# Score products of a local attention on 64 array rows each, in two steps of four heads

## The chip, the cores and the metric

The kernel runs on one core of one Trainium2 chip. Five engines work from queues of their own and meet at semaphores: TensorE (PE, with its weight loads as PEld), VectorE (DVE), ScalarE (ACT), GpSimd (POOL), and SyncE (SP), which starts the DMAs. The metric is the device time of one execution in microseconds (us).

## What is computed

The input is 8 batches of 1024 tokens of width 256. The program has two parts. The first is a modulated LayerNorm and a 16-head attention, which the change doesn't touch. The second is a block of two layers over the result. Cut to what matters, a layer is:

```
q, k, v = split(shift_token(x) @ wqkv)        # 8 heads of 64
q, k = rotary(l2norm(q) * qs), rotary(l2norm(k) * ks)
sim  = 8 * q @ k.T       # a window of 128 queries against its own and the previous 128 keys
attn = softmax(mask(sim))
x = x + (attn @ v) @ wo
h = layernorm(shift_token(x)) * g + b
x = x + (a * gelu(g_)) @ w2 + b2              # a, g_ = split(h @ w1 + b1)
```

## The kernel before

The second part works on two streams at once, `X` and `Y`, which are two batches (`S[0]` and `S[1]`, tiles with the suffixes `_s0` and `_s1`). Each stream has four PSUM banks, from `bk` on (0 and 4). A loop (`windows`) runs over the 8 windows of 128 tokens of a batch and over 4 pairs of batches: 32 windows. In each window both layers `l` = 0 and 1 are done, each in one call of `half`. There are 64 such half windows; in one, X and Y both do a layer's work, with Y about half of a layer behind.

`half` holds TensorE's order, written out by hand as a string of steps. The letter X or Y names the stream; what follows names the step, which the PE block's `blk` carries out:

- `w2` (line 721): the second product of the feed-forward, 6 products, the last on 42 rows only, since 682 hidden columns are cut in 128s
- `uT` (L737): transposes of the layer's input; `q01`, `q0a`, `q0b`, `q2a`, `q2b` (L746): the products for Q, K and V
- `t` (L758): transposes of Q (into bank `bk`) and K (into bank `bk` + 1)
- `s0` to `s3` (L769): the scores, two heads in each step
- `p` (L777, L785): transposes of the softmax's result, then the product with V, in which even heads write partitions 0 to 63 and odd heads 64 to 127
- `woa`, `wob` (L794), `sh` (L800: the shift by one token), `h` (L805: transposes of LayerNorm's result `hl`), `w1a`, `w1b` (L814)

For the scores ScalarE (step `B`, L901) copies the transposed Q out of PSUM into `qz`, a tile with 128 rows for each of 8 heads. Rows 0 to 63 of an even head and 64 to 127 of an odd one are written, and the others hold zeros that GpSimd wrote once (L1563). K is kept as `kT`, two heads in 128 rows (DVE, L1259). So each head's product runs over all 128 rows, and the zeros take the neighbour's K out. Head h goes into bank h // 2, the even head in its first half.

VectorE has an order of its own (`turn`). It reads the scores from PSUM, one instruction for a head (L1270: scale, mask and maximum), in the steps `B2`, `B2a`, `B2b`, `B2c` of two heads. Around them for the other stream stand: `C1`, `C2` (residual and LayerNorm statistics, L1289 to L1306), `C3` (`hl`, L1310), `D1` (`hlT`, L1315), `D2` (the gated product, L1326, which `w2` needs), `F` (the residual after `w2`, L1206) and `U` (`uT`, L1231). A waiting instruction holds up all that is behind it on its engine. ScalarE takes the exponential (L909), GpSimd the reciprocal roots (L1523, L1543).

An f32 product is one MATMUL in the program, and appears in the trace as two passes with a weight load each. Counts in the trace are therefore twice those in the program's order.

Of the kernel before, what the change touches and what calls it, by code (L numbers as in the profile page):

```python
# [25 lines left out]
P = 128  # L26
# [40 lines left out]
def build(nc, x, Wa, ba, We, be, Wi, Wo, Wv, Wout, Wout_sw, head_vec, sgn, wqkv, q_scale, k_scale,  # L67
# [7 lines left out]
    with ctx:  # L75
# [73 lines left out]
        with ExitStack() as scope:  # L149
# [14 lines left out]
                qz=tmp(f"qz_s{s}", [P, LH, P]),  # L164
# [77 lines left out]
        for s in range(2):  # L242
            S[s].update({"s_" + n: sem(f"s{s}_{n}") for n in (
                "mask_in ln0_ag ln0_rs ln0 uT_ps carry uT qkv sq vev ssum "
                "rn rope kn qkT_ps qz kT s_ps sm exp rz pn pT_ps pT o_ps oT kvprev "
                "wo_ps u1 sh_ps sh ub ln_ag ln_rs hl hl_ps hlT g_ps gelu act w2_ps u2 "
                "oo out").split()})
        X, Y = S

        def half(l, it, do, prev=True):  # L250

            before = (1 - l, it - 1 if l == 0 else it)
            for step in ("Xw2 Ys2 XuT Ys3 Xq01 Yp Xq2a Ywoa Ywob Xt Ysh Xq2b Xs0 Xs1 Xs2 Yh Xs3 Yw1a Yw1b "
                         "Xp | Yw2 Xwoa YuT Xwob Yq0a Xsh Yq0b Yq2a Xh Yq2b Xw1a Yt Xw1b Ys0 Ys1").split():
                if step == "|":  # L260
# [258 lines left out]
        def _(pe):  # L519
# [205 lines left out]
            def blk(name, w, l, it, prev=True):  # L725
# [36 lines left out]
                elif name in ("s0", "s1", "s2", "s3"):  # L762
# [69 lines left out]
            for name in ("s2", "s3", "p", "woa", "wob", "sh", "h", "w1a", "w1b"):  # L832
# [5 lines left out]
        def _(act):  # L838
# [48 lines left out]
            def blk(name, w, l, it):  # L887
# [67 lines left out]
            act.wait_ge(s_zero, 9)  # L955
# [12 lines left out]
        def _(dve):  # L968
# [248 lines left out]
            def blk(name, w, l, t, it, prev=True):  # L1217
# [43 lines left out]
                elif name in ("B2", "B2a", "B2b", "B2c"):  # L1261
# [4 lines left out]
                    for h in {"B2": range(0, 2), "B2a": range(2, 4), "B2b": range(4, 6), "B2c": range(6, 8)}[name]:  # L1266
                        if h % 2 == 0:
                            dve.wait_ge(w["s_s_ps"], n * (LH // 2) + h // 2 + 1)
                            dve.nop(nofuse=True)
                        ins = dve.tensor_tensor_reduce(out=w["big"][:, h, :],  # L1270
                                                       in0=psum[:, bk + h // 2, (h % 2) * 2 * P:(h % 2 + 1) * 2 * P],
# [110 lines left out]
            dve.wait_ge(s_zero, 9)  # L1382
# [30 lines left out]
        def _(gp):  # L1413
# [147 lines left out]
            zeros = [w["qz"][:] for w in S] + [zero[:]] + [z for w in S for z in (w["kT"][:, :, :, 0:P], w["v"][:, :, 0, :], w["crow"][:])]  # L1561
# [66 lines left out]
```

## Time and profile before

| | us |
|---|---|
| median of 3 runs | 6025.16 |
| lowest and highest | 6024.61, 6032.83 |
| the profiled execution, from its first to its last instruction | 6027.8 |
| the second part in it, from about 2590 us on | 3440 |

A row of the timeline gives the start, the duration from the first start to the last modelled end, the engine, line, operation and tiles, the number of instructions merged, and in brackets the idle time before it and what ended it. Ends of matmuls are modelled and overlap the next start: a pass of 256 columns has a mean of 391 ns while the next starts 216 ns behind it. So a TensorE that is shown busy is not shown full.

### The profile page before, as it was taken

How to read it: one execution, taken by the hardware profiler on the slowest of the kernel's cores; microseconds unless marked ns; L12 is line 12 of the kernel's file. 1: busy time of each engine (PE TensorE's matmuls, PEld its weight loads, DVE VectorE, ACT ScalarE, POOL GpSimd, SP SyncE). 2: the span in 40 equal slices, each digit the busy share in tenths (PEclk: the TensorE clock that was granted, in tenths of full speed). 3: DMA queues.
4: the chain of work that ended last, by engine and by line, in shares of the span. 5: the costliest groups of instructions: out<-in, count | busy, mean ns of one | idle time of the engine just before them, and what ended most of it. 6: DMA issues, size and time to landing. Idle time of an engine off the chain costs nothing.

```text
span 6027.8 us, 93748 instructions
## 1 busy us (share of the span) xinstructions
PE 5630.7 (93%) x29772; PEld 3135.8 (52%) x29772; DVE 4292.4 (71%) x11183; ACT 2725.3 (45%) x5409; POOL 1024.0 (17%) x1341
## 2 busy tenths in 40 slices
PE   4999999999989898979999999999999999999998
PEld 1232323232322222257767677777677776777776
DVE  5776766767667676657777777777777777777776
ACT  0434444443535353534444444445444444544444
POOL 1010101010101010022222222222222222222221
PEclk7999999999999999989999999999999999999999
DMA  4322213121221313010000000000000000000000
GB/s 114 76 43 46 43 33 56 26 57 32 49 40 42 47 34 54 12 35 7 8 7 6 26 11 9 7 6 10 26 9 8 6 10 22 14 7 8 7 6 8
DMA packets 163936, 161.02 MB, mean 27 GB/s; under 512 B 26100, under 2 KB 155976, under 8 KB 163408
## 3 DMA queue, kind: packets, MB, share of 16 engines
q1 hardware_dynamic: 163536, 156.42, 12.4%
q8 instruction: 162, 2.65, 0.2%
q14 instruction: 238, 1.95, 0.1%
HBM read 111.48 MB, written 44.09 MB: 26 GB/s over the span
## 4 chain that ended last, share of the span: by engine, by line
PE 77%; DVE 13%; issue 5%; DMA 2%; SPq 1%; POOL 1%; ACT 1%; DVEq 0%; POOLq 0%; ACTq 0%
PE psum L614 15%; PE psum L814 12%; PE psum L746 9%; PE psum L583 8%; PE psum L603 7%; PE psum L721 5%; PE psum L785 4%; PE psum L794 4%; PE psum L777 3%; PE psum L769 3%; DVE mx L1074 3%; PE psum L758 2%; DVE big_s L1270 2%; PE psum L552 2%; DMA stack<-parts_d 1%
## 5 line engine op out<-in xcount | busy, mean ns | idle before, releaser
L1074 DVE TENSOR_REDUCE mx<-psum 128x1 f32<-128x512 f32 x2048 | 1358.3, 689 | 583.5 <-PE psum L583 577.8
L868 ACT ACTIVATE pr<-psum 128x1024 f32<-128x1024 f32 x1024 | 999.4, 1021 | 1343.8 <-PE psum L603 1343.7
L614 PE MATMUL psum<-pr,vg 128*32 128x512 f32 x4096 | 989.6, 607 | 0.4 <-ACT pr L868 0.4
L583 PE MATMUL psum<-stack 96*128 96x512 bf16 x2048 | 823.9, 406 | 106.4 <-DMA stack<-parts_d 54.4
L814 PE MATMUL psum<-hlT_s,w_sb 128*128 128x128 f32 (+1 forms) x6144 | 787.9, 281 | 24.2 <-DVE hlT_s L1315 21.8
L909 ACT ACTIVATE big_s<-big_s,mxl_s 128x256 f32<-128x256 f32 x1024 | 507.5, 496 | 658.0 <-DVE mxl_s L1278 658.0
L814 PEld LDWEIGHTS psum<-hlT_s,w_sb 128*128 128x128 f32 (+1 forms) x6144 | 693.6, 180 | 158.3 <-ACT hlT_s L924 55.4
L583 PEld LDWEIGHTS psum<-stack 96*128 96x128 bf16 x2048 | 198.0, 97 | 1085.2 <-DVE mx L1074 930.0
L746 PE MATMUL psum<-wqkv_sb,uT_s 128*128 128x512 f32 x1536 | 747.6, 610 | 1.0 <-DVE uT_s L1231 1.0
L603 PE MATMUL psum<-stack 99*128 99x512 bf16 x2048 | 623.2, 387 | 19.8 <-issue 18.5
L769 PE MATMUL psum<-kT_s,qz_s 128*128 128x256 f32 x2048 | 518.6, 392 | 0.0
L1270 DVE CUSTOM_DVE_ANT_0 big_s<-psum,mask_s,rn_s 128x256 f32<-128x256 f32 x1024 | 436.9, 475 | 11.2 <-PE psum L769 5.6
L769 PEld LDWEIGHTS psum<-kT_s,qz_s 128*128 128x128 f32 x2048 | 368.4, 192 | 112.9 <-ACT qz_s L901 48.8
L1523 POOL TENSOR_TENSOR rn_s<-ss_s,neghalf 128x8 f32<-128x8 f32 x256 | 420.1, 1657 | 19.0
L721 PE MATMUL psum<-w_sb,pT_s 128*128 128x256 f32 (+1 forms) x1536 | 391.6, 397 | 6.6 <-issue 4.8
L891 ACT ACTIVATE pT_s<-psum 128x1024 f32<-128x1024 f32 x128 | 131.2, 1025 | 567.4 <-PE psum L746 565.8
L746 PEld LDWEIGHTS psum<-wqkv_sb,uT_s 128*128 128x128 f32 x1536 | 264.8, 192 | 229.8 <-issue 198.3
L603 PEld LDWEIGHTS psum<-stack 99*128 99x128 bf16 x2048 | 196.2, 99 | 283.0 <-issue 70.5
L1285 DVE TENSOR_SCALAR big_s<-big_s,rz_s 128x256 f32<-128x256 f32 x1024 | 315.4, 350 | 18.2
L721 PEld LDWEIGHTS psum<-w_sb,pT_s 128*128 128x128 f32 (+1 forms) x1536 | 271.7, 190 | 101.2 <-issue 59.4
L1485 POOL TENSOR_TENSOR vg<-hn,zt 128x512 f32<-128x512 f32 x32 | 33.9, 1058 | 1627.4 <-PE psum L614 1118.4
L1326 DVE SCALAR_TENSOR_TENSOR pT_s<-psum,b_sb,pT_s 128x128 f32<-128x128 f32 (+1 forms) x768 | 209.1, 341 | 124.4 <-ACT pT_s L932 115.5
(166 smaller groups left out, 6764.5 us busy)
## 6 DMA issues: line engine op xcount, KB each, us to landing
stack<-parts_d SPq DMA_DIRECT2D x384, 128.0 KB, 6.4
parts_d<-parts SPq DMA_DIRECT2D x64, 384.0 KB, 2.5
hn<-in_x SPq DMA_DIRECT2D x8, 1024.0 KB, 9.2
xr<-in_x SPq DMA_DIRECT2D x8, 1024.0 KB, 5.7
x_d<-xr SPq DMA_DIRECT2D x8, 1024.0 KB, 4.4
tab<-tab_d SPq DMA_DIRECT2D x32, 256.0 KB, 2.6
mask_s<-in_mask SPq DMA_DIRECT2D x64, 128.0 KB, 2.3
out_x<-o_s SPq DMA_DIRECT2D x64, 128.0 KB, 1.7
```

Source lines behind the costliest of these rows:

```text
L583: pe.matmul(psum[:, 6 + kh, :], stack[0:KS, g % 2, 0, u % 2, h, a * P:(a + 1) * P], stack[0:KS, g % 2, 1, kh, h, :], start=True, stop=True ...
L603: mm = pe.matmul(psum[:, h, :], stack[0:KS + PART, (u // 2) % 2, 1, kc // 4, h, (kc % 4) * P:(kc % 4 + 1) * P], stack[0:KS + PART, (u // 2 ...
L614: mm = pe.matmul(psum[h * VW:(h + 1) * VW, 4 + u % 2, :], vg[:, (u // 2) % 2, kc, h, :], pr[:, e % 2, h, :], start=(kc == 0), stop=(kc == ...
L721: mm = pe.matmul(psum[:, bk, 0:D], hid[0:rows, cc, :], w2_sb[0:rows, l, cc, :], start=(cc == 0), stop=(cc == FC - 1))
L746: mm = pe.matmul(psum[:, bk + m, :], w["uT"][:, l, k * (P + 1):k * (P + 1) + P], wqkv_sb[:, l, k, m * INNER:(m + 1) * INNER], start=(k == ...
L769: mm = pe.matmul(psum[:, bk + h // 2, (h % 2) * 2 * P:(h % 2 + 1) * 2 * P], w["qz"][:, h, :], w["kT"][:, l, h // 2, :], start=True, stop=True)
L814: mm = pe.matmul(psum[0:rows, bk + 1 + m // 4, (m % 4) * P:(m % 4 + 1) * P], w1_sb[:, l, k, col:col + rows], w["hlT"][:, k, :], start=(k = ...
L868: act.activation(pr[:, e % 2, 2 * pair:2 * pair + 2, :], psum[:, 2 * pair:2 * pair + 2, :], ACT.Exp, scale=DH ** -0.5).then_inc(s_exp, 1)
L909: ins = act.activation(w["big"][:, h, :], w["big"][:, h, :], ACT.Exp, bias=w["mx"][:, h:h + 1], accum_out=w["z"][:, h:h + 1])
L1074: dve.tensor_reduce(mx[:, u % 2, m, kh:kh + 1], psum[:, 6 + kh, :], AX.X, ALU.max).then_inc(s_max, 1)
L1270: ins = dve.tensor_tensor_reduce(out=w["big"][:, h, :], in0=psum[:, bk + h // 2, (h % 2) * 2 * P:(h % 2 + 1) * 2 * P], in1=w["mask"][:], s ...
L1523: gp.tensor_tensor(w["rn"][:, half_h], w["ss"][:, half_h], neghalf[:, 0:LH], ALU.pow).then_inc(w["s_rn"], 1)
```

## The change

A head's score product now takes only its own 64 rows of both operands. `qz` becomes `qT`, 4 x 128 columns, filled by one ACTIVATE over 128 partitions. Even heads write banks 0 and 2 of the stream, odd heads banks 1 and 3 (`score_place`). The four steps of two heads become two of four, `sa` and `sb`; TensorE's order, VectorE's waits and the counts of semaphores follow, and two buffers need no zeros.

```
-            for step in ("Xw2 Ys2 XuT Ys3 Xq01 Yp Xq2a Ywoa Ywob Xt Ysh Xq2b Xs0 Xs1 Xs2 Yh Xs3 Yw1a Yw1b "
-                         "Xp | Yw2 Xwoa YuT Xwob Yq0a Xsh Yq0b Yq2a Xh Yq2b Xw1a Yt Xw1b Ys0 Ys1").split():
+            for step in ("Xw2 Ysb XuT Xq01 Yp Xq2a Ywoa Ywob Xt Ysh Xq2b Xsa Xsb Yh Yw1a Yw1b "
+                         "Xp | Yw2 Xwoa YuT Xwob Yq0a Xsh Yq0b Yq2a Xh Yq2b Xw1a Yt Xw1b Ysa").split():
...
+        def score_place(h):
+            return h // 4 * 2 + h % 2, h // 2 % 2 * 2 * P, slice(h % 2 * LD, (h % 2 + 1) * LD)
...
-                    if name == "s0":
-                        pe.wait_ge(w["s_qz"], n + 1)
+                    if name == "sa":
+                        pe.wait_ge(w["s_qT"], n + 1)
                         pe.wait_ge(w["s_kT"], n + 1)
-                    if name == "s2":
+                    else:
                         pe.wait_ge(w["s_vev"], n + 1)
-                    for h in (2 * int(name[1]), 2 * int(name[1]) + 1):
-                        mm = pe.matmul(psum[:, bk + h // 2, (h % 2) * 2 * P:(h % 2 + 1) * 2 * P], w["qz"][:, h, :],
-                                       w["kT"][:, l, h // 2, :], start=True, stop=True)
+                    for h in range(0, 4) if name == "sa" else range(4, 8):
+                        bank, col, rows = score_place(h)
+                        mm = pe.matmul(psum[:, bk + bank, col:col + 2 * P], w["qT"][rows, h // 2, :],
+                                       w["kT"][rows, l, h // 2, :], start=True, stop=True)
                     mm.then_inc(w["s_s_ps"], 1)
...
-                    for hh in range(2):
-                        ins = act.activation(w["qz"][hh * LD:(hh + 1) * LD, hh:LH:2, :],
-                                             psum[hh * LD:(hh + 1) * LD, bk, :].rearrange("p (m q) -> p m q", q=P),
-                                             ACT.Copy)
-                    ins.then_inc(w["s_qz"], 1)
+                    act.activation(w["qT"][:], psum[:, bk, :].rearrange("p (m q) -> p m q", q=P), ACT.Copy) \
+                        .then_inc(w["s_qT"], 1)
...
-                        if h % 2 == 0:
-                            dve.wait_ge(w["s_s_ps"], n * (LH // 2) + h // 2 + 1)
+                        if h % 4 == 0:
+                            dve.wait_ge(w["s_s_ps"], n * 2 + h // 4 + 1)
```

TensorE's order where a half window ends and the next begins, before. `_s0` is stream X, `_s1` is Y, `w2_sb` and `w1_sb` are weights:

```order
L814 MATMUL psum<-hlT_s0,w1_sb 42x128 x2
L769 MATMUL psum<-kT_s1,qz_s1 128x256 x4
L718 ISA
L721 MATMUL psum<-w2_sb,pT_s0 128x256 x6
L769 MATMUL psum<-kT_s1,qz_s1 128x256 x2
L733 ISA
L737 MATMUL psum<-ident,u0_s0 128x128 x2
L769 MATMUL psum<-kT_s1,qz_s1 128x256 x2
L741 REGISTER_ALU
L746 MATMUL psum<-wqkv_sb,uT_s0 128x512 x4
```

The same place after the change (the lines are three to five higher):

```order
L819 MATMUL psum<-hlT_s0,w1_sb 42x128 x2
L774 MATMUL psum<-kT_s1,qT_s1 128x256 x4
L721 ISA
L724 MATMUL psum<-w2_sb,pT_s0 128x256 x6
L774 MATMUL psum<-kT_s1,qT_s1 128x256 x4
L736 ISA
L740 MATMUL psum<-ident,u0_s0 128x128 x2
L744 REGISTER_ALU
L749 MATMUL psum<-wqkv_sb,uT_s0 128x512 x4
```

Y's last two heads moved from behind the transposes of X's input to ahead of them, and nothing stands between those and the products for Q, K and V.

TensorE's order in the middle of a half window, before:

```order
L758 MATMUL psum<-ident,big_s0 128x128 x8
L800 MATMUL psum<-u_s1,turned 128x128
L746 MATMUL psum<-wqkv_sb,uT_s0 128x512
L769 MATMUL psum<-kT_s0,qz_s0 128x256 x6
L805 MATMUL psum<-ident,hl_s1 128x128 x2
L769 MATMUL psum<-kT_s0,qz_s0 128x256 x2
L814 MATMUL psum<-hlT_s1,w1_sb 128x128 x10
```

The same place after the change:

```order
L761 MATMUL psum<-ident,big_s0 128x128 x8
L805 MATMUL psum<-u_s1,turned 128x128
L749 MATMUL psum<-wqkv_sb,uT_s0 128x512
L774 MATMUL psum<-kT_s0,qT_s0 128x256 x8
L810 MATMUL psum<-ident,hl_s1 128x128 x2
L819 MATMUL psum<-hlT_s1,w1_sb 128x128 x10
```

X's last two heads moved ahead of the transposes of Y's `hl`; between those and the product with `w1` nothing is left.

## Rows read from the trace of the kernel before

**Rows 1.** The page: busy time of TensorE, its share of the span, instructions

```profile
PE 5630.7 (93%) x29772; PEld 3135.8 (52%) x29772; DVE 4292.4 (71%) x11183; ACT 2725.3 (45%) x5409; POOL 1024.0 (17%) x1341
```

**Rows 2.** Waits from 2640 to 6010 us: who for whom, total us, times, longest us

```profile
PE psum L805 <- DVE hl_s L1310: 52.8, 64, 3.5
...
PE psum L737 <- DVE u_s L1206: 32.3, 18, 4.4
```

**Rows 3.** Line 769, the score products: who waited for it (us, times)

```profile
  DVE big_s L1270: 5.6, 7
```

**Rows 4.** Timeline, all engines, middle of a half window and behind it

```profile
4583.35 2.78 PE L769 MATMUL psum<-kT_s,qz_s 128*128 128x256 f32 x12
...
4584.71 0.48 DVE L1270 CUSTOM_DVE_ANT_0 big_s<-psum,mask_s,rn_s 128x256 f32<-128x256 f32 x1
...
4586.25 0.63 DVE L1310 TENSOR_SCALAR hl_s<-ush_s,mv_s,rs_s 128x128 f32<-128x128 f32 x1
...
4586.94 0.44 PE L805 MATMUL psum<-ident,hl_s 128*128 128x128 f32 x2 [0.80 <-DVE hl_s L1310]
...
4587.21 1.03 PE L769 MATMUL psum<-kT_s,qz_s 128*128 128x256 f32 x4
...
4587.80 0.72 DVE L1315 TENSOR_SCALAR hlT_s<-psum,lnv 128x128 f32<-128x128 f32 x2
...
4588.57 6.05 PE L814 MATMUL psum<-hlT_s,w_sb 128*128 128x128 f32 x48 [0.33 <-DVE hlT_s L1315]
...
4594.55 1.97 PE L777 MATMUL psum<-ident,big_s 128*128 128x128 f32 x16
...
4596.45 1.97 PE L785 MATMUL psum<-pT_s,v_s 128*64 128x128 f32 x32
```

**Rows 5.** Timeline, TensorE and VectorE, start of a half window of layer 1

```profile
4564.38 1.63 DVE L1326 SCALAR_TENSOR_TENSOR pT_s<-psum,b_sb,pT_s 128x128 f32<-128x128 f32 x6
...
4566.10 3.02 PE L721 MATMUL psum<-w_sb,pT_s 128*128 128x256 f32 x12
...
4569.05 1.13 PE L769 MATMUL psum<-kT_s,qz_s 128*128 128x256 f32 x4
4569.15 0.42 DVE L1206 TENSOR_TENSOR u_s<-psum,u_s 128x256 f32<-128x256 f32 x1 [1.32 <-PE psum L721]
...
4570.02 0.38 PE L737 MATMUL psum<-ident,u_s 128*128 128x128 f32 x2
...
4570.62 0.43 DVE L1231 COPY uT_s<-psum 128x256 f32<-128x256 f32 x1
...
4571.10 3.70 PE L746 MATMUL psum<-wqkv_sb,uT_s 128*128 128x512 f32 x8
```

**Rows 6.** Timeline, TensorE: last full pass of L721, then its 42-row passes

```profile
4514.13 0.79 PE L721 MATMUL psum<-w_sb,pT_s 128*128 128x256 f32 x2
...
4514.44 0.70 PE L721 MATMUL psum<-w_sb,pT_s 42*128 42x256 f32 x2
```

**Rows 7.** Stretches: from:to, us, busy us of each engine, clock, DMA share, GB/s

```profile
3548.80:3555.70 6.90, 6.90 (x17) 4.64 (x16) 1.80 (x7) 0.00 (x0) 0.00 (x0) 0.51 0.00 1
...
3767.30:3770.70 3.40, 3.40 (x9) 2.01 (x8) 2.74 (x12) 0.28 (x1) 0.00 (x0) 0.50 0.00 0
...
4621.90:4628.00 6.10, 4.86 (x16) 2.32 (x15) 4.11 (x17) 1.71 (x9) 0.00 (x0) 1.00 0.00 1
```

**Rows 8.** Timeline, TensorE: stalls, and two starts of layer-0 half windows, one disturbed

```profile
3547.40 4.41 PE L721 MATMUL psum<-w_sb,pT_s 128*128 128x256 f32 x12 [2.32 <-issue]
...
3767.01 0.42 PE L737 MATMUL psum<-ident,u_s 128*128 128x128 f32 x2 [1.45 <-DVE u_s L1206]
...
3775.09 2.05 PE L785 MATMUL psum<-pT_s,v_s 128*64 128x128 f32 x32
...
3873.95 0.41 PE L737 MATMUL psum<-ident,u_s 128*128 128x128 f32 x2 [1.19 <-DVE u_s L1206]
...
3881.41 1.97 PE L785 MATMUL psum<-pT_s,v_s 128*64 128x128 f32 x32
```

More of the change, by code:

```diff
@@ L163, in build @@
                 pT=tmp(f"pT_s{s}", [P, LH, 2, P]),
-                qz=tmp(f"qz_s{s}", [P, LH, P]),
+                qT=tmp(f"qT_s{s}", [P, LH // 2, P]),
                 kT=tmp(f"kT_s{s}", [P, LAYERS, LH // 2, 2 * P]),
@@ L244, in build @@
                 "mask_in ln0_ag ln0_rs ln0 uT_ps carry uT qkv sq vev ssum "
-                "rn rope kn qkT_ps qz kT s_ps sm exp rz pn pT_ps pT o_ps oT kvprev "
+                "rn rope kn qkT_ps qT kT s_ps sm exp rz pn pT_ps pT o_ps oT kvprev "
                 "wo_ps u1 sh_ps sh ub ln_ag ln_rs hl hl_ps hlT g_ps gelu act w2_ps u2 "
@@ L761, in blk @@
                             mm.then_inc(w["s_qkT_ps"], 1)
[L762 to L764 removed]
+                elif name in ("sa", "sb"):
+                    if name == "sa":
+                        pe.wait_ge(w["s_qT"], n + 1)
                         pe.wait_ge(w["s_kT"], n + 1)
[L766 removed]
+                    else:
                         pe.wait_ge(w["s_vev"], n + 1)
[L768 to L770 removed]
+                    for h in range(0, 4) if name == "sa" else range(4, 8):
+                        bank, col, rows = score_place(h)
+                        mm = pe.matmul(psum[:, bk + bank, col:col + 2 * P], w["qT"][rows, h // 2, :],
+                                       w["kT"][rows, l, h // 2, :], start=True, stop=True)
                     mm.then_inc(w["s_s_ps"], 1)
@@ L831, in _ @@
             w2_block(X, 1, last * 2 + 1)
-            for name in ("s2", "s3", "p", "woa", "wob", "sh", "h", "w1a", "w1b"):
+            for name in ("sb", "p", "woa", "wob", "sh", "h", "w1a", "w1b"):
                 blk(name, Y, 1, last)
@@ L954, in _ @@
             act.wait_ge(s_wf, 16 * loads[1])
-            act.wait_ge(s_zero, 9)
+            act.wait_ge(s_zero, 7)
             turn(0, 0, prev=False)
@@ L1266, in blk @@
                     for h in {"B2": range(0, 2), "B2a": range(2, 4), "B2b": range(4, 6), "B2c": range(6, 8)}[name]:
-                        if h % 2 == 0:
-                            dve.wait_ge(w["s_s_ps"], n * (LH // 2) + h // 2 + 1)
+                        if h % 4 == 0:
+                            dve.wait_ge(w["s_s_ps"], n * 2 + h // 4 + 1)
                             dve.nop(nofuse=True)
-                        ins = dve.tensor_tensor_reduce(out=w["big"][:, h, :],
-                                                       in0=psum[:, bk + h // 2, (h % 2) * 2 * P:(h % 2 + 1) * 2 * P],
+                        bank, col, _ = score_place(h)
+                        ins = dve.tensor_tensor_reduce(out=w["big"][:, h, :], in0=psum[:, bk + bank, col:col + 2 * P],
                                                        in1=w["mask"][:], scale=w["rn"][:, h:h + 1], scalar=-3.4e38,
@@ L1381, in _ @@
             dve.wait_ge(s_wf, 16 * loads[1])
-            dve.wait_ge(s_zero, 9)
+            dve.wait_ge(s_zero, 7)
             dve.wait_ge(s_xs0_in, 64)
@@ L1559, in _ @@
             gp.nop(nofuse=True)
-            zeros = [w["qz"][:] for w in S] + [zero[:]] + [z for w in S for z in (w["kT"][:, :, :, 0:P], w["v"][:, :, 0, :], w["crow"][:])]
+            zeros = [zero[:]] + [z for w in S for z in (w["kT"][:, :, :, 0:P], w["v"][:, :, 0, :], w["crow"][:])]
             for n, buf in enumerate(zeros):
```

## The prediction

> **What bounds the kernel now.** I read the page first [rows 1]: TensorE is busy for 5630.7 us, 93% of a span of 6027.8 us, so a change that takes passes from TensorE looks like a gain. Busy time here counts modelled ends, and passes overlap, so the second view was the list of waits over the second part of the kernel, from 2640 to 6010 us, where the changed step runs [rows 2]. TensorE waits there for LayerNorm's result (`hl_s`) 64 times, once in each half window, and 18 times for the residual `u_s`, up to 4.4 us. The third view is the changed line itself: who waits for the score products [rows 3]? VectorE, 7 times, for 5.6 us in all. Next to nobody is late because of this step. The fourth view, the timeline of two joints of a half window, says why, and the argument hangs on it [rows 4, 5].
>
> One half window is 53.2 us long (3767.01 to 3873.95 is two of them, 106.9 us, with a disturbance of about 0.6 us in it) [rows 8]. It has two score blocks of 8 heads. An f32 product shows in the trace as two passes, so a block has 16 passes of 256 columns. Twelve passes took 2.78 us, the last of them 0.38 alone, which is 0.216 us from start to start [rows 4]. All 2048 passes are then 442 us of TensorE.
>
> **The change, part by part.**
>
> *The paired passes.* Even heads use rows 0 to 63 and odd heads rows 64 to 127, into different banks. Nothing in the trace shows two row halves at work together. The nearest row is the product with V (L785), whose heads lie in two column halves: 32 passes of 128 columns took 1.97 us, exactly as long as 16 full passes of 128 columns at L777 [rows 4]. So two halves of the array do run side by side, each with a weight load of its own. The bounds are 8 slots of 0.216 us in place of 16 passes (saves 1.73 us a block, 221 us in all) and no overlap at all (saves nothing). I take the full pairing, since that row is complete to the hundredth.
>
> *The switches.* Going to another tile shape costs. Before the 42-row passes of L721 the start-to-start time is 0.31 us in place of 0.216 [rows 6], and the next pass comes late too, since its weights were not loaded ahead: two such passes and the way back take 0.62 us (to 4515.06, where the score product starts) in place of 0.43. I count 0.19 us for each switch. The new order has three more of them in each half window: before `Xsa`, after `Xsb`, and between `Ysa` and `Xw2`. One disappears as a cost, since `Ysb` follows the 42-row passes in their own shape. If all three lay on the path they would cost 3 x 64 x 0.19 = 36 us; at each of them TensorE waits anyway, as shown next, so I count zero. The Trainium skill ("TensorEngine Tiling (Array Packing)", Key Properties) states that changing the tiling mode, not just the tile, drains TensorE, and the same page promises up to twice the speed at a contraction of 64 or less. The 0.09 us at the 42-row passes agree with the first; by the two alone, with no look at who waits, the sum would be 221 - 36 us of gain.
>
> *Joint 1, X's scores, before `Yh`* [rows 4]. Before: 12 score passes from 4583.35, then `Yh` at 4586.94, 4 score passes at 4587.21, `Yw1a` at 4588.57. `Yh` starts 0.06 us after the second `hl_s` ended (4586.25 + 0.63), and `Yw1a` 0.05 us after `hlT_s` ended (4587.80 + 0.72). Both are times of VectorE. Its own queue ran: LayerNorm's statistics, the first two score heads at 4584.71, `hl_s`, two more heads, `hlT_s`. None of it waits for scores. After: `Xsa` and `Xsb` start at 4583.44 (switch), with slots 0.32 and then 0.216 apart; the last starts at 4585.06 and ends at 4585.44. `Xsa`'s last slot ends at about 4584.58, ahead of VectorE's first head at 4584.71, so VectorE keeps its times, with 0.1 us to spare. Then `Yh` still starts at 4586.94 and `Yw1a` at 4588.57. **The whole saving of this block turns into waiting.** The four passes that filled the time between `Yh` and `Yw1a` are gone from there as well.
>
> *Joint 2, Y's first four heads, before `Xw2`* [rows 5]. `Xw2` needs all six products of L1326, which end at 4566.01; it started at 4566.10. It can't start more than 0.03 us earlier: 64 x 0.03 = 2 us.
>
> *Joint 3, Y's last four heads, around `XuT`* [rows 5]. `Ysb` takes 4 slots in place of 2 x 4 passes. Before `XuT`: 4569.05 to 4570.02 is 0.97 us with its switch; four slots of 0.216 and a switch back are 0.95, started 0.09 earlier. The residual was ready at 4569.57, so `XuT` gains 0.1 us. The other four passes stood between `XuT` and `Xq01` and hid VectorE's copy of `uT_s`, which ended at 4571.05 with `Xq01` at 4571.10. The cover is gone and the copy is not shorter, so `Xq01` starts where it did. In the layer-0 halves `XuT` waits 1.19 us for the residual already (3873.95) [rows 8], and gains nothing. Sum: 32 x 0.1 = 3 us.
>
> *The rest.* ScalarE copies the transposed Q in one ACTIVATE in place of two, and it is not late at the scores; VectorE waits for half as many steps; GpSimd clears two buffers fewer while the kernel waits for a DMA. Nothing.
>
> So the engines' order leaves 5 us of the 221. The saved time becomes idle time of TensorE, at places where it was thin before.
>
> *The clock.* TensorE's granted clock is 1.00 nearly throughout this part and falls to 0.50 (1.2 GHz) now and then, after a stall. Six falls lie in it. Of the 18 waits for `u_s` the three near 4.4 us were followed by one each, and of the 15 between 1.2 and 1.5 us one was: the fall from 3767.3 to 3770.7 came behind a stall of 1.45 us, while behind the fourteen others it stayed at 1.00, as from 4621.9 on [rows 2, 7, 8]. The other two falls, the one from 3548.8 on among them, followed stalls of 2.3 and 2.5 us, the only ones of that size (3547.40). The low stretches lasted 3.4 us (once) or 6.8 us (five times) [rows 7]. After the change joint 1 has a stall of 1.50 us (4585.44 to 4586.94), two short passes, and one of 1.19 us (4587.38 to 4588.57): 2.7 us of 3.1, in every half window. That is past the stalls that fell once in fifteen and past those that fell each time, but with work in its middle. I take a fall in 6 of 10; the ends are 1 in 15 and all.
>
> What a fall costs: what follows is `Yw1a`, 48 passes back to back in 6.05 us, and then L777 and L785 with no wait shown [rows 4]. TensorE is the bound there, and a pass at half clock takes twice as long, so 3.4 us at 0.50 lose 1.7 us. Of a stretch of 6.8 us a part lies in the stall itself, so it loses 3.1 at most. I take 2.2. The sum is 64 x 0.6 x 2.2 = 84 us (ends 64/15 x 1.7 = 7 and 64 x 3.1 = 198). At joint 3 in layer 0 there are 1.19 + 0.85 us of stall: 32 x 0.5 falls at 0.6 us. That price is the one at 3767: from `XuT` to L785 it took 8.08 us, against 7.46 us one window later [rows 8]. That is 10 us more.
>
> **Sum against the profiled execution:** 6027.8 - 5 + 84 + 10 = 6117. The median of the runs is 2.6 us under that span, so 6114; I say 6115 us, 1.5% slower.
>
> **The rivals.**
>
> *The clock holds* (the other side: not slower). All is as above, but the two passes of `Yh` in the middle of the stall are enough to keep the clock at 1.00, as the 1.19 us stalls mostly do. Price: 0 in place of 94. Time 6020 us. It decides at joint 1: fewer than one fall in six of the half windows and the result is within 0.4%, fewer than one in eight (8 x 2.2 = 18 us, less the 5) near 0.2%. The Trainium skill ("TensorEngine Tiling (Array Packing)", PSUM Bottleneck) warns that tiling speeds up TensorE but not the evacuation of PSUM; VectorE's queue at joint 1 is that, and by this rule alone this rival's time comes out.
>
> *The row halves don't overlap.* Then a block is 16 passes plus a switch, `Xsa` ends at 4583.44 + 0.32 + 6 x 0.216 + 0.38 = 4585.44, and VectorE's first head waits from 4584.71 to 4585.5. `hl_s` stands behind it in VectorE's queue, and TensorE behind `hl_s`: 0.78 us a half, 50 us, and some 13 us more at Y's block. Time 6088 us. For it: no row shows row halves together. Against: L785.
>
> *VectorE's times were set by scores after all* (faster). The 5.6 us of its waits [rows 3] and the 0.39 us between residual and `XuT` in 32 halves bound what it could give: 18 us, so 6007 to 6012 us. For more than that, the chain of joint 1 must be shorter than I read it.
>
> **How the numbers follow.** A measurement of this kernel can tell about 0.2% (12 us) from no change. Chances: clock falls 0.69 (6040 to 6240), clock holds 0.17, no overlap 0.07, faster 0.07. The likeliest gives 6115 us. The range of 8 in 10 reaches down to take in the clock that holds, 6018, and up to 6200, since 198 us need every half to lose the most. Faster by over 0.2%: 0.07; within 0.2%: 0.17; slower: 0.76.
>
> **What would show each step right or wrong.** L774 has 16 passes a block in pairs with equal starts, 8 slots in about 1.9 us (else: no overlap). The wait for `hl_s` at `Yh` grows from 0.80 to about 1.5 us and one of about 1.2 us appears at `Yw1a`; if they don't, the chain was misread and there may be a gain. `Xq01` waits 0.7 us or so behind `uT_s`, where it had no wait. `Xw2` starts as long after L1326's products as before. The granted clock shows some 40 to 55 low stretches behind 2640 us in place of six, most of them starting in `Yw1a`; with ten or fewer the forecast falls to the rival's. Wrong altogether would be a VectorE that starts its score heads at joint 1 more than 0.1 us from where it did, measured from its copy of kT.

## The result, and the profile after

The changed kernel takes 6082.17 us (median of 4 runs, 6080.74 to 6083.91), the kernel before 6024.89 (4 runs, 6024.57 to 6032.83). The ratio is 1.009, with a 95% interval of 1.0076 to 1.0105: 0.9% slower. The profiled execution has a span of 6080.9 us, 53.1 more than before.

The page of the changed kernel gives the busy time of each engine, its share of the span and its instructions, and the group of the score products (busy us, mean ns of one, idle time before it); beside [rows 1]:

```profile
PE 5493.7 (90%) x29772; PEld 3014.6 (50%) x29772; DVE 4295.0 (71%) x11183; ACT 2648.2 (44%) x5281; POOL 1020.5 (17%) x1339
...
L774 PE MATMUL psum<-kT_s,qT_s 64*128 64x256 f32 x2048 | 300.5, 396 | 0.0
```

TensorE is busy for 137 us less, and the kernel is longer by 53. The waits of TensorE in the second part of the changed kernel, 2640 to 6065 us (who for whom: us, times, longest), beside [rows 2]:

```profile
PE psum L810 <- DVE hl_s L1312: 98.9, 64, 3.5
PE psum L819 <- DVE hlT_s L1317: 76.5, 64, 1.2
PE psum L749 <- DVE uT_s L1233: 44.5, 63, 0.7
PE psum L724 <- DVE pT_s L1328: 41.5, 62, 0.7
PE psum L740 <- DVE u_s L1208: 35.7, 18, 4.8
```

The wait for `hl_s` has gone from 52.8 to 98.9 us. Who waited for the score products is almost unchanged [rows 3]:

```profile
  DVE big_s L1273: 5.0, 8
```

The timeline of the changed kernel at joint 1 (start, us, engine, line, tiles, count, and in brackets the idle time and who ended it), beside [rows 4]:

```profile
4617.19 0.69 DVE L1261 COPY kT_s<-psum 128x512 f32<-128x512 f32 x1 [0.42 <-PE psum L761]
...
4618.17 2.00 PE L774 MATMUL psum<-kT_s,qT_s 64*128 64x256 f32 x16
...
4619.46 0.48 DVE L1273 CUSTOM_DVE_ANT_0 big_s<-psum,mask_s,rn_s 128x256 f32<-128x256 f32 x1
...
4620.97 0.63 DVE L1312 TENSOR_SCALAR hl_s<-ush_s,mv_s,rs_s 128x128 f32<-128x128 f32 x1
...
4621.65 0.44 PE L810 MATMUL psum<-ident,hl_s 128*128 128x128 f32 x2 [1.49 <-DVE hl_s L1312]
...
4622.52 0.72 DVE L1317 TENSOR_SCALAR hlT_s<-psum,lnv 128x128 f32<-128x128 f32 x2
...
4623.29 6.05 PE L819 MATMUL psum<-hlT_s,w_sb 128*128 128x128 f32 x48 [1.20 <-DVE hlT_s L1317]
```

The 16 passes take 2.00 us where 12 took 2.78. TensorE's next step starts, as before, 0.05 us behind `hl_s` (4620.97 + 0.63), and the one after it 0.05 us behind `hlT_s`. Everything that was saved stands in the brackets.

The same joint elsewhere in the changed kernel, TensorE alone, and then the stretches around it (from:to, us, busy us of each engine, granted clock, DMA share, GB/s), beside [rows 7]:

```profile
3037.93 2.00 PE L774 MATMUL psum<-kT_s,qT_s 64*128 64x256 f32 x16
3041.51 0.44 PE L810 MATMUL psum<-ident,hl_s 128*128 128x128 f32 x2 [1.58 <-DVE hl_s L1312]
3043.16 7.61 PE L819 MATMUL psum<-hlT_s,w_sb 128*128 128x128 f32 x48 [1.21 <-DVE hlT_s L1317]
3050.70 1.97 PE L782 MATMUL psum<-ident,big_s 128*128 128x128 f32 x16
```

```profile
3044.50:3047.80 3.30, 3.30 (x16) 2.67 (x15) 3.12 (x16) 2.91 (x10) 0.00 (x0) 0.50 0.00 0
...
3047.90:3050.60 2.70, 2.70 (x24) 2.49 (x23) 0.31 (x1) 2.06 (x7) 0.00 (x0) 1.00 0.00 0
```

Behind the two stalls the granted clock is 0.50, that is 1.2 GHz, for 3.4 us, and 2.4 GHz again after it. The product with `w1` takes 7.61 us instead of 6.05, and nothing behind it makes that up.

Over the part behind 2640 us the clock record of the changed kernel has 50 such low stretches, where the kernel before has 7 (one of those lies in its tail, which the forecast had left out). A low stretch is called a fall below; one that begins behind the last pass of the kernel isn't counted. They start here, in a line's passes or in the wait just ahead of them:

| low stretches that start in | before | after |
|---|---|---|
| the product with `w1` (L819; L814 before, where the one lies in the tail) | 1 | 31 |
| the QKV products (L749) | 0 | 12 |
| the transposes of `u_s` (L740; L737 before) | 3 | 3 |
| elsewhere | 3 | 4 |
| lasting 3.4 us / 6.8 us | 1 / 6 | 43 / 7 |

All 31 of the first row lie at joint 1: 27 start in the product with `w1` and four in the wait between it and the transposes ahead.

I measured the half windows from one start of `Yh` to the next; there are 63 such periods. The shorter kind, without a fall, is 51.87 us long before and 51.82 after; the longer kind 52.70 and 52.65. A half window of the shorter kind with a fall in the product with `w1` has 53.2 to 53.5 (54.6 the one time that it lasted 6.8 us). In the fall above, single passes of that product start 213 ns apart, and 111 ns behind it. The 63 together grew from 3346.3 to 3399.5 us, which is the whole difference of the spans. It divides into 31 falls at joint 1 at about 1.5 us (47), twelve at the QKV products at some 0.65 us (8; the halves they lie in went from 54.3 to 54.9), and 63 x 0.05 = 3 us gained: 52 of 53.

### The profile page after: what moved, and what is told of

Same layout as the page of the kernel before. It is cut to its first block, busy times and chain, and to the rows that moved or that the text cites. A ratio compares the mean times of both kernels' runs of the same rounds, so it can differ in the third digit from the quotient of the medians.

```text
span 6080.9 us, 93420 instructions
## 1 busy us (share of the span) xinstructions
PE 5493.7 (90%) x29772; PEld 3014.6 (50%) x29772; DVE 4295.0 (71%) x11183; ACT 2648.2 (44%) x5281; POOL 1020.5 (17%) x1339
## 4 chain that ended last, share of the span: by engine, by line
PE 76%; DVE 14%; issue 5%; DMA 2%; SPq 1%; POOL 1%; ACT 0%; DVEq 0%; POOLq 0%; ACTq 0%
PE psum L617 15%; PE psum L819 12%; PE psum L749 10%; PE psum L586 8%; PE psum L606 7%; PE psum L724 5%; PE psum L790 4%; PE psum L799 4%; PE psum L782 4%; DVE mx L1076 3%; PE psum L761 2%; DVE big_s L1273 2%; PE psum L555 2%; DVE pT_s L1328 1%; DMA stack<-parts_d 1%
## 5 line engine op out<-in xcount | busy, mean ns | idle before, releaser
L586 PE MATMUL psum<-stack 96*128 96x512 bf16 x2048 | 823.8, 406 | 105.7 <-DMA stack<-parts_d 52.8
L819 PE MATMUL psum<-hlT_s,w_sb 128*128 128x128 f32 (+1 forms) x6144 | 838.4, 292 | 78.9 <-DVE hlT_s L1317 76.5
L819 PEld LDWEIGHTS psum<-hlT_s,w_sb 128*128 128x128 f32 (+1 forms) x6144 | 740.6, 190 | 206.3 <-DVE hlT_s L1317 91.9
L749 PE MATMUL psum<-wqkv_sb,uT_s 128*128 128x512 f32 x1536 | 769.2, 625 | 45.5 <-DVE uT_s L1233 45.5
L749 PEld LDWEIGHTS psum<-wqkv_sb,uT_s 128*128 128x128 f32 x1536 | 271.5, 197 | 288.2 <-issue 211.3
L1328 DVE SCALAR_TENSOR_TENSOR pT_s<-psum,b_sb,pT_s 128x128 f32<-128x128 f32 (+1 forms) x768 | 209.2, 342 | 150.0 <-PE psum L819 92.0
L774 PE MATMUL psum<-kT_s,qT_s 64*128 64x256 f32 x2048 | 300.5, 396 | 0.0
L1208 DVE TENSOR_TENSOR u_s<-psum,u_s 128x256 f32<-128x256 f32 x128 | 54.3, 424 | 341.4 <-PE psum L724 276.9
```

What stands on the lines that cost most here:

```text
L586: pe.matmul(psum[:, 6 + kh, :], stack[0:KS, g % 2, 0, u % 2, h, a * P:(a + 1) * P], stack[0:KS, g % 2, 1, kh, h, :], start=True, stop=True ...
L749: mm = pe.matmul(psum[:, bk + m, :], w["uT"][:, l, k * (P + 1):k * (P + 1) + P], wqkv_sb[:, l, k, m * INNER:(m + 1) * INNER], start=(k == ...
L819: mm = pe.matmul(psum[0:rows, bk + 1 + m // 4, (m % 4) * P:(m % 4 + 1) * P], w1_sb[:, l, k, col:col + rows], w["hlT"][:, k, :], start=(k = ...
```

## The experiments

All kernels were timed beside the kernel before on the same chip. "Idle products" in what follows are two or four passes of 256 columns at a place, a weight times the identity, into a bank that is written anew before anyone reads it; their results go nowhere. Half windows are given as above, without a fall.

**1. Give TensorE idle work where it now waits.** If the lost 0.9% is the clock alone, passes that do nothing must win it back; if it is the new order or the coarser waits, they can only cost time.

```diff
-            for step in ("Xw2 Ysb XuT Xq01 Yp Xq2a Ywoa Ywob Xt Ysh Xq2b Xsa Xsb Yh Yw1a Yw1b "
+            for step in ("Xw2 Ysb XuT Xfc Xq01 Yp Xq2a Ywoa Ywob Xt Ysh Xq2b Xsa Xsb Yfa Yh Yfb Yw1a Yw1b "
...
+                elif name in ("fa", "fb", "fc"):
+                    for _ in range(1 if name == "fc" else 2):
+                        pe.matmul(psum[:, bk + 3, 0:2 * P], ident[:], wqkv_sb[:, l, 0, 0:2 * P], start=True, stop=True)
```

> The changed kernel with idle passes of TensorE put into its stalls: two products of 128x256 into an unused bank (four passes, 0.86 us) between X's scores and the transposes of Y's hl, the same again between those and the product with w1, and one (0.43 us) between the transposes of X's input and the products for Q, K and V. Their results are read by nobody. Theory (the clock): the stalls shrink to 0.6, 0.3 and 0.4 us, nothing that anyone waits for moves, the low stretches behind 2640 us fall from 50 to under 10, and the time falls by 50 to 60 us, to 6018 to 6026 us, though TensorE does 320 products more. Rival (the added switches of tile shape and the lost cover cost the 57 us by themselves): the added passes bring nothing or cost more, 6082 us or above.

Measured: 6022.22 us (6014.33 to 6027.66, 10 runs), kernel before 6025.25; ratio 0.9993 (0.9984 to 1.0003). Its joint 1, TensorE:

```profile
4576.49 2.00 PE L777 MATMUL psum<-kT_s,qT_s 64*128 64x256 f32 x16
4578.42 1.13 PE L767 MATMUL psum<-wqkv_sb,ident 128*128 128x256 f32 x4
4579.98 0.44 PE L813 MATMUL psum<-ident,hl_s 128*128 128x128 f32 x2 [0.43 <-DVE hl_s L1315]
4580.25 1.03 PE L767 MATMUL psum<-wqkv_sb,ident 128*128 128x256 f32 x4
4581.62 6.05 PE L822 MATMUL psum<-hlT_s,w_sb 128*128 128x128 f32 x48 [0.33 <-DVE hlT_s L1320]
```

The stalls are 0.43 and 0.33 us, the low stretches went from 50 to 12 (under ten were expected), none of them in the product with `w1`, and the half windows are 51.83 us, as in the changed kernel. 632 more passes than the changed kernel has make it 60 us faster. This shows the cause: the whole loss is the clock, and without it the change is worth nothing that can be told (3 us in 6025, within its interval).

**2. Fill one of the two stalls.** Only the second one, between `Yh` and `Yw1a`: the first is left at 1.49 us. This tells whether one long stall is enough.

```diff
-            for step in ("Xw2 Ysb XuT Xq01 Yp Xq2a Ywoa Ywob Xt Ysh Xq2b Xsa Xsb Yh Yw1a Yw1b "
+            for step in ("Xw2 Ysb XuT Xq01 Yp Xq2a Ywoa Ywob Xt Ysh Xq2b Xsa Xsb Yh Yfb Yw1a Yw1b "
```

> As fill_both, but with only the four passes between the transposes of Y's hl and the product with w1. The stall of 1.5 us ahead of those transposes and the one behind the transposes of X's input stay. Theory (the clock falls when both stalls of joint 1 together are long): the two stalls are apart again as in the kernel before (there 0.80 and 0.33 us, here 1.5 and 0.3), so most falls in the product with w1 go (they are some 30 of 50) and the ones around the layer-0 start stay; 6082 falls to 6035 to 6050 us. Rival (any stall of 1.5 us does it): about as many falls as in the changed kernel, 6075 to 6085 us.

Measured: 6043.17 us (6038.88 to 6054.02, 6 runs), ratio 1.0037 (1.0024 to 1.0049). There are 25 low stretches, nine of them in the product with `w1`. Waits of this kernel from 2640 to 6040 us:

```profile
PE psum L813 <- DVE hl_s L1315: 98.9, 64, 3.5
...
PE psum L822 <- DVE hlT_s L1320: 22.0, 64, 0.8
```

The first stall is untouched (98.9 us, as in the changed kernel), the second is gone, and 22 of the 31 falls with it. It takes both stalls for most of them. The stall of 1.49 to 1.58 us alone still does it nine times in 64.

**3. The new order without the paired passes.** The changed kernel's steps, banks and waits, but each head again on all 128 rows with the zero-padded `qz`. This is nearly the second rival of the prediction built as a kernel: the passes don't overlap, but there is no switch of tile shape either.

```diff
-                        mm = pe.matmul(psum[:, bk + bank, col:col + 2 * P], w["qT"][rows, h // 2, :],
-                                       w["kT"][rows, l, h // 2, :], start=True, stop=True)
+                        mm = pe.matmul(psum[:, bk + bank, col:col + 2 * P], w["qz"][:, h, :],
+                                       w["kT"][:, l, h // 2, :], start=True, stop=True)
...
```

> The order of the change without its pairing: four-head steps at the changed places and the changed banks, but each head over all 128 rows with zeros (qz), as before. Row halves can't overlap then. Theory (pairing is what keeps VectorE on time): the first four heads of X end 0.6 us after VectorE wants them, Y's last four reach 0.4 to 1.0 us into the next step. 2 x 0.6 + 0.4 + 1.0 us a window of two halves, 32 windows: 80 us slower than before, 6100 us, with few low stretches (under 15). Rival (pairing has no effect on the time, only the order has): 6082 us, like the changed kernel.

Measured: 6094.61 us (6088.72 to 6097.35, 4 runs), ratio 1.0113 (1.0097 to 1.013). Only 12 low stretches, but half windows of 53.14 and 53.8 us, 1.2 to 1.3 longer. Joint 1 of this kernel:

```profile
4568.33 3.69 PE L774 MATMUL psum<-kT_s,qz_s 128*128 128x256 f32 x16
...
4570.45 0.48 DVE L1276 CUSTOM_DVE_ANT_0 big_s<-psum,mask_s,rn_s 128x256 f32<-128x256 f32 x1 [0.80 <-PE psum L774]
...
4572.21 0.44 PE L810 MATMUL psum<-ident,hl_s 128*128 128x128 f32 x2 [0.18 <-DVE hl_s L1315]
4573.85 6.05 PE L819 MATMUL psum<-hlT_s,w_sb 128*128 128x128 f32 x48 [1.20 <-DVE hlT_s L1320]
```

VectorE waits 0.80 us for the fourth head and `hl_s` stands behind that in its queue; the rival's working gave 0.78. So the order that comes with the change costs 70 us on its own, and the paired passes pay for it: from 6094.6 down to 6022 once the clock holds. The change "is worth nothing" only as a sum of these two. The stall of 1.20 us before L819 stands here 64 times too, with no long one ahead of it, and no fall starts in L819.

**4. A stall of 1.20 us alone, in the kernel before.** X's last two heads ahead of `Yh`, all else as it was.

```diff
-            for step in ("Xw2 Ys2 XuT Ys3 Xq01 Yp Xq2a Ywoa Ywob Xt Ysh Xq2b Xs0 Xs1 Xs2 Yh Xs3 Yw1a Yw1b "
+            for step in ("Xw2 Ys2 XuT Ys3 Xq01 Yp Xq2a Ywoa Ywob Xt Ysh Xq2b Xs0 Xs1 Xs2 Xs3 Yh Yw1a Yw1b "
```

> The kernel before with one edit: X's last two heads (Xs3) stand ahead of the transposes of Y's hl, as in the changed order, in place of behind them; full-row passes, steps of two heads. The last score pass then starts 0.86 us later and fills the stall of 0.80 us there, and a stall of some 1.2 us stands alone in front of the product with w1. Theory (a move inside waiting time costs nothing while the clock holds, and one stall of 1.2 us seldom drops it): hl_s is still what is waited for, or TensorE is late by 0.0 to 0.1 us; falls stay at 6 to 12, time 6024 to 6035 us. Rival (the order costs by itself: the cover in front of w1 was needed): 0.86 us in 64 half windows, 6080 us.

Measured: 6022.01 us (6018.05 to 6032.3, 10 runs), kernel before 6023.98; ratio 0.9998 (0.9988 to 1.0008), 8 low stretches. Its timeline:

```profile
4575.48 3.65 PE L769 MATMUL psum<-kT_s,qz_s 128*128 128x256 f32 x16
4579.06 0.44 PE L805 MATMUL psum<-ident,hl_s 128*128 128x128 f32 x2
4580.70 6.05 PE L814 MATMUL psum<-hlT_s,w_sb 128*128 128x128 f32 x48 [1.20 <-DVE hlT_s L1315]
```

The wait of 0.80 us before `Yh` took the two heads in without loss, and the 1.20 us stall that opened behind it costs nothing. Moving these two heads ahead is free: a stall of 1.20 us alone brings no falls there.

**5. Partners further apart.** Heads in the order 0, 2, 1, 3: the two row halves no longer alternate in the program. I expected the pairing to need neighbours. One run.

```diff
-                    for h in range(0, 4) if name == "sa" else range(4, 8):
+                    for h in (0, 2, 1, 3) if name == "sa" else (4, 6, 5, 7):
```

> The changed kernel with the heads of a step in the order 0, 2, 1, 3: the two that share rows 0 to 63 come first, then the two of rows 64 to 127. Theory (a pass can only run beside one of the other row half that stands next to it in the queue): of a step's 8 passes only some pair up, the starts are no longer in pairs throughout, a step takes 6 to 7 slots in place of 4, VectorE's first head at joint 1 is up to 0.4 us late, and the time is 6090 to 6110 us. Rival (each row half works through its own passes, wherever they stand): four slots and 6082 us.

Measured: 6095.87 us, beside 6025.25 for the kernel before; 52 low stretches, 11 of them 6.8 us long (50 and 7 in the changed kernel). Joint 1's scores:

```profile
4621.42 2.10 PE L774 MATMUL psum<-kT_s,qT_s 64*128 64x256 f32 x16
```

Sixteen passes still take 2.10 us, against 2.00 in pairs of neighbours. The time lies in the forecast range, but by luck: the mechanism that I expected isn't there. Counted from the first, the single starts are 0, 13, 320, 333, 536, 549, 752, 765, 967, 981 ns, five pairs, and then 1183, 1293, 1399, 1509, 1615, 1725, three pairs 110 ns apart. In the changed kernel they are 0, 7, 320, 327, 536, 543 ns and so on, to 1615 and 1622. I infer that in the five pairs a pass on rows 64 to 127 runs beside one that stands four passes ahead of it in the program; the trace doesn't name a pass's rows. A block takes 0.1 us more. The span is 13 us longer than the changed kernel's. About 7 of them are in half windows of 51.94 us without a fall, where it was 51.82. The rest goes with the clock (215.0 us low in all, against 194.5).

**6. Uncover the copy of `uT`.** Joint 3 had kept its order in the forecast. `XuT` is moved ahead of Y's last four heads, so that these hide VectorE's copy again, with the idle products of joint 1 kept.

```diff
-            for step in ("Xw2 Ysb XuT Xfc Xq01 Yp Xq2a Ywoa Ywob Xt Ysh Xq2b Xsa Xsb Yfa Yh Yfb Yw1a Yw1b "
+            for step in ("Xw2 XuT Ysb Xq01 Yp Xq2a Ywoa Ywob Xt Ysh Xq2b Xsa Xsb Yfa Yh Yfb Yw1a Yw1b "
```

> fill_both with Y's last four heads behind the transposes of X's input (Xw2 XuT Ysb Xq01) in place of ahead of them, and without the idle passes at that place. It measures the switches of tile shape where they lie on the path. In layer-1 halves XuT can start about 0.3 us earlier; in all halves four slots with a switch on both sides (0.09 + 0.10 + 0.86 + 0.09) stand between XuT and the products for Q, K and V, 0.3 us more than VectorE's copy of uT needs. Theory (a switch costs 0.19 us on the path): +0.3 us in layer 0, -0.3 + 0.3 in layer 1, 32 x 0.3 = 10 us over fill_both, 6028 to 6036 us. Rival (switches cost next to nothing): 6008 to 6016 us, since 0.3 us are won in each layer-1 half.

Measured: 6069.51 us (6064.85 to 6079.81, 4 runs), ratio 1.0081 (1.0065 to 1.0098); 33 us above the forecast range, a miss. Who VectorE's score heads waited for, and the place in the timeline:

```profile
  PE psum L777: 58.3, 71
```

```profile
4594.11 1.14 PE L777 MATMUL psum<-kT_s,qT_s 64*128 64x256 f32 x8
...
4594.40 0.42 DVE L1236 COPY uT_s<-psum 128x256 f32<-128x256 f32 x1
4595.17 3.70 PE L749 MATMUL psum<-wqkv_sb,uT_s 128*128 128x512 f32 x8
...
4595.75 0.48 DVE L1276 CUSTOM_DVE_ANT_0 big_s<-psum,mask_s,rn_s 128x256 f32<-128x256 f32 x1 [0.93 <-PE psum L777]
...
4598.71 2.62 PE L785 MATMUL psum<-ident,big_s 128*128 128x128 f32 x16
```

I had looked at TensorE's side only. In VectorE's queue these four heads stand right behind the copy, and now they wait 0.93 us for scores; softmax follows, and the transposes of its result take 2.62 us, where they take 1.91 to 2.04 in the layer-1 halves of experiment 1's kernel. Half windows are 52.43 in place of 51.83, and there are 19 low stretches in place of 12. **6b.** The same move without any idle products, one run, shows that the order alone does it:

```diff
-            for step in ("Xw2 Ysb XuT Xq01 Yp Xq2a Ywoa Ywob Xt Ysh Xq2b Xsa Xsb Yh Yw1a Yw1b "
+            for step in ("Xw2 XuT Ysb Xq01 Yp Xq2a Ywoa Ywob Xt Ysh Xq2b Xsa Xsb Yh Yw1a Yw1b "
```

> The changed kernel with only Y's last four heads moved behind the transposes of X's input, no idle passes anywhere. Told by uT_first: there VectorE's score heads stood right behind its copy of uT and waited for the scores, 0.6 us in each half window (64 x 0.6 = 38 us, of the 47 us measured over fill_both). The same must show here on top of the changed kernel, less the falls that stood at that place: halves of 52.4 us where no fall is in them, in place of 51.8, about 6082 + 38 - 12 = 6108 us. Rival (in uT_first the idle passes were part of the loss): halves stay under 52.0 us, 6085 us or less.

Measured: 6117.27 us, beside 6021.7; 62 low stretches (39 of 3.4 us in the product with `w1`), half windows of 52.43 again. On top of the changed kernel that is 0.6 us in the shorter kind of half window, 0.44 in the longer (52.96 against 52.52), and 12 more falls. The second part grows by 43 us.

**7. Shorten the chain that bounds joint 1.** If both the kernel before and the changed one are bounded there by VectorE's queue, both gain alike when a link leaves it. Y's `hlT` (the copy of the transposes with LayerNorm's weights) goes to ScalarE, which was idle there; in its window the step stands between V and E of X, and it leaves VectorE's. First on the kernel of experiment 1:

```diff
+                if prev:
+                    blk("H", Y, *before)
...
-                if prev:
-                    blk("D1", Y, *before)
...
```

> fill_both with Y's hlT (scale and shift of the transposed hl) made by ScalarE, which is idle there, in place of VectorE, where it stood behind two score heads. VectorE makes hlT at 0.42 us after the transposes ended and takes 0.72; ScalarE can start 0.05 us after them and takes 0.85 (it does the same for X). Theory (joint 1 is set by the chain statistics, hl, transposes, hlT, and by nothing of the scores): the product with w1 starts 0.25 us earlier in each half window and TensorE is the bound after it: 64 x 0.25 = 16 us, 6022 falls to 6003 to 6010 us. Rival (VectorE's heads behind it or ScalarE's exponentials take the gain back): 6018 to 6030 us.

and the same edit on the kernel before:

> The kernel before with the same edit as hlT_on_act: Y's hlT on ScalarE. Theory: joint 1 has the same chain in the kernel before, and X's last two heads (0.86 us) still fit between the transposes and the earlier hlT, so the same 0.25 us a half window come out, 6025 falls to 6005 to 6013 us: the pairing adds a few us at most to what the chain allows. Rival (only the paired passes leave TensorE early enough to use it): 6020 us or above.

Measured: 6002.97 us (5995.99 to 6007.65, 6 runs), ratio 0.9968 (0.9955 to 0.998), and 6001.47 us (5998.16 to 6005.0, 5 runs), ratio 0.9963 (0.9949 to 0.9977). The two are within each other's interval; the second is 3.5 us below its forecast range. The kernel before with this edit:

```profile
4564.06 0.63 DVE L1312 TENSOR_SCALAR hl_s<-ush_s,mv_s,rs_s 128x128 f32<-128x128 f32 x1
...
4564.76 0.44 PE L805 MATMUL psum<-ident,hl_s 128*128 128x128 f32 x2 [0.80 <-DVE hl_s L1312]
...
4565.23 0.81 ACT L924 ACTIVATE hlT_s<-psum,lnv 128x128 f32<-128x128 f32 x2 [3.26 <-PE psum L805]
...
4566.09 6.05 PE L814 MATMUL psum<-hlT_s,w_sb 128*128 128x128 f32 x48
```

From `Yh` to `Yw1a` it is 1.33 us, where it was 1.63 [rows 4], and the half windows follow: 51.59 (from 51.87), and 51.40 (from 51.83) in the kernel with paired passes. That is the test of what bounds the kernel: two blocks with eight slots of 0.216 us less each, 3.5 us of score passes taken off TensorE, moved a half window by 0.05 us, 0.3 us taken off this chain moved it by 0.28 to 0.43. The larger gain is the one with paired passes, so with the shorter chain they are worth something: over the 48 half windows with no fall in either kernel the paired one is 6.4 us ahead. Over 14 others, where it has more falls (16 low stretches in all, against 6), it is 9.1 us behind. These are the two fastest kernels of the study; both beat the kernel before and the changed one.

**8. Fill the last stall.** Of the 16 low stretches left in the first kernel of experiment 7, ten start in the QKV products or the idle product just ahead of them, behind a wait of 1.38 us (at 4809.55) for the residual (layer 0). Two more idle products between `Ysb` and `XuT` in that layer should remove them.

```diff
-            for step in ("Xw2 Ysb XuT Xfc Xq01 Yp Xq2a Ywoa Ywob Xt Ysh Xq2b Xsa Xsb Yfa Yh Yfb Yw1a Yw1b "
+            for step in ("Xw2 Ysb Xfd XuT Xfc Xq01 Yp Xq2a Ywoa Ywob Xt Ysh Xq2b Xsa Xsb Yfa Yh Yfb Yw1a Yw1b "
...
+                    for _ in range({"fc": 1, "fd": 2 * (l == 0 and prev)}.get(name, 2)):
```

> hlT_on_act with two idle products (0.86 us) more in front of the transposes of X's input, in layer 0 alone (not in the first window), where TensorE waits 1.5 us for the residual. In hlT_on_act 10 of 16 falls start in the products for Q, K and V behind that place. Theory (those falls follow from that stall and the one behind it together): they go, 10 falls at about 1.0 us each, 6003 falls to 5990 to 5998 us. Rival (they come from something else, or the added passes delay the transposes): 6001 to 6010 us.

Measured: 6008.99 us (6006.9 to 6012.19, 10 runs), ratio 0.9978 (0.9969 to 0.9988): slower by 6 us than without them, a miss. Two starts of layer-0 half windows of this kernel, one where TensorE waits for the residual and one where it doesn't:

```profile
4815.91 1.13 PE L767 MATMUL psum<-wqkv_sb,ident 128*128 128x256 f32 x4
4817.36 0.41 PE L740 MATMUL psum<-ident,u_s 128*128 128x128 f32 x2 [0.33 <-DVE u_s L1213]
```

```profile
5451.09 1.13 PE L767 MATMUL psum<-wqkv_sb,ident 128*128 128x256 f32 x4
5452.06 0.38 PE L740 MATMUL psum<-ident,u_s 128*128 128x128 f32 x2
```

The ten falls are gone (6 low stretches are left), and where one had been, the half window went from 54.7 to 53.8 us, as long as those with the wait and no fall. But in windows without the wait the idle passes lie on the path: 52.36 became 53.26, and 14 half windows with no fall in either kernel are longer by this 0.9 us. Idle work is free only where the engine waits each time.

## Why the prediction was right, and where it was not

**The direction and its cause: right.** "The whole saving of this block turns into waiting" and the clock then falls: experiment 1 takes the falls away and with them the loss, by experiment 4 the short stall alone does nothing, by experiment 2 the long one alone brings nine falls, and the other 22 need both. The forecast was 6115 us; the time is 33 us lower, within the range. The range was wide, from 6018 to 6200 us, since it took in the clock that holds.

**The paired passes: right.** Eight slots, in pairs 7 ns apart, the first 320 ns long and the others 216; "in about 1.9 us" was 2.00 by the row with the last pass's end. Taking the product with V as the nearest row held. The rival without overlap is refuted by the row itself, and experiment 3 shows that its price was well worked out: 6088 forecast, 6094.6 measured.

**The switches: right as far as seen.** The first score pass of X starts 0.52 us behind the last one of the products for Q, K and V, where passes of those are 0.43 apart: the 0.09 of the forecast. The first slot of a block is 0.10 us longer than the others, and the half window doesn't get longer. Between the 42-row passes and `Ysb` it was better than said, since they overlap (below).

**Joint 1: right to 0.01 us.** The forecast had stalls of 1.50 and 1.19 us; they are 1.49 (1.58 in every second half window) and 1.20. VectorE starts its first head 2.27 us behind its start of the copy of kT, where it was 2.24 before.

**Joint 2: right.** `Xw2` starts 0.06 us behind the products of L1328, before 0.09. The wait of 0.66 us that now stands there is time in which the other passes no longer hide it:

```profile
4599.03 1.13 PE L774 MATMUL psum<-kT_s,qT_s 64*128 64x256 f32 x8
4599.14 1.63 DVE L1328 SCALAR_TENSOR_TENSOR pT_s<-psum,b_sb,pT_s 128x128 f32<-128x128 f32 x6
...
4600.83 2.84 PE L724 MATMUL psum<-w_sb,pT_s 128*128 128x256 f32 x11 [0.66 <-DVE pT_s L1328]
```

**Joint 3: right.** `XuT` starts 0.34 us behind the residual, before 0.45, and `Xq01` waits 0.71 us behind `uT_s`. The sum of all engine terms, 5 us gained, measured 3 (0.05 us a half window in place of 0.08). I said nothing of what else the order at joint 3 holds up; experiment 6 showed that these four heads may not come later by even 1 us.

**The number of falls: nearly right.** "Some 40 to 55 low stretches in place of six, most starting in `Yw1a`": 50, of them 31. By its own sum there were to be 54 new ones (38 and 16); 43 came. I had taken 6 in 10 half windows for joint 1 (38); it was 31 of 64. No row gave that share, only its ends of 1 in 15 and all, so it came near by luck as much as by reading. Joint 3 in layer 0 was 16 falls at 0.6 us, 10 us; it was twelve at about 0.65, 8 us.

**The price of a fall: the term that was mis-sized.** I took 2.2 us, between 1.7 for a low stretch of 3.4 us and 3.1 for one of 6.8; five of the six in the kernel before had the longer kind [rows 7]. Of the 50 after the change 43 had the shorter. A fall in the product with `w1` cost 1.5 us (6.05 to 7.61 us, half window 51.82 to 53.4). So the term was 31 x 1.5 = 47 us in place of 84. Of these 37 us, the count explains (38 - 31) x 2.2 = 15 and the price 31 x 0.7 = 22. Of the 0.2 us between 1.7 and 1.5 half is that a pass takes 213 ns in place of 111, less than twice as long (3.4 x 102 / 213 = 1.6); the rest is open. The row nearest to joint 1 was the single one of 3.4 us, which followed a stall of 1.45 us [rows 7, 8]. I couldn't have known that from the length of the stall, though. In the changed kernel the stalls before `Xw2` at 3562.60 and 4436.57 are 3.32 and 3.46 us long, and their low stretches lasted 3.4 us, where before 2.32 and 2.45 us were followed by 6.8. At joint 1 two of the 31 lasted 6.8 us.

**What stays open.** In which half windows the clock falls is not told by the stalls. 25 of the 31 falls lie in one kind of half window (31 of them, with a stall of mostly 1.58 us before `Yh`), 6 in the other (32, mostly 1.49), and from 5216 us on it is every second half window without exception. In experiment 2 it is the other way round: six of its nine falls lie in the second kind. The stall before `Yh` is thus not what picks the half window. Experiments 2 and 4 tell only that the 1.2 us stall alone brought no fall there and the one of 1.5 us alone nine in 64. What sets how long a low stretch lasts is open too.

## What to carry to other kernels

Before passes are taken off TensorE, look who starts its next step: if that start lies 0.05 us behind another engine's result, the saving becomes idle time, and idle time can cost more than it looks, because two stalls of 1.5 and 1.2 us in a row brought half speed, mostly for 3.4 us, into the work behind them in 31 of 64 half windows. Where the stall is there each time, passes that nobody reads win that back (60 us here), but where it is there only sometimes they cost what they take. The gain itself was in the chain: one link of 0.3 us moved to an idle engine was worth 0.3 to 0.4%, with or without the change.

## What the runs showed of the hardware

*Row halves are paired out of the order of the program.* Beside experiment 5 there is this row of the changed kernel at joint 3, where odd heads' passes on rows 64 to 127 start beside the last passes on 42 rows:

```profile
4603.20 0.48 PE L774 MATMUL psum<-kT_s,qT_s 64*128 64x256 f32 x1
...
4603.51 0.38 PE L724 MATMUL psum<-w_sb,pT_s 42*128 42x256 f32 x1
4603.52 1.23 PE L774 MATMUL psum<-kT_s,qT_s 64*128 64x256 f32 x7
```

`Ysb` stands behind both 42-row passes in the program; its first pass starts before the second of them. The trace does not name a pass's row half, but it marks the pass that raises the step's semaphore, which is the program's last (odd head 7, rows 64 to 127). In all 64 blocks at this place it is the sixth of the eight to start, here at 4604.05; two more start behind it, at 4604.16 and 4604.37. So the passes on rows 64 to 127 run ahead of those on rows 0 to 63. The Trainium skill ("TensorE: Matmul & The Clock Gate", Part 3: Packing small matmuls) says that matmuls start and end strictly in order, with no reordering. Measured starts across row halves disagree with that here; what holds within one row half the trace can't tell. Whoever counts on the last pass's semaphore to cover passes of another row half should look at this first. The changed kernel does so; VectorE reads the first of these heads at 4605.81, 1.4 us behind the start of the last pass, so nothing came of it here.

*A first pass of another shape.* The first slot behind a change of shape was 320 ns, the others 216, at all three kinds of place. The Trainium skill ("TensorEngine Tiling (Array Packing)", Key Properties) says that a change of the tiling mode drains TensorE; the 0.10 us agree, but don't show it by themselves: behind a wait and with no change of shape a first slot is as much longer (the product with `w1` at 3043.16: 213 ns, then 112). Two places had no wait ahead of them. The first 42-row pass starts 0.31 us behind the pass before it in place of 0.216 [rows 6], and the first score pass of X 0.52 us in place of 0.43. No half window grew by the new switches.
